# Turning the second norm's result with transposing DMAs instead of TensorE, in a fused RWKV and mixture-of-experts kernel

## The chip, the cores and the metric

The kernel runs on one core of a Trainium2 chip. The metric is the device time of one execution in microseconds (us); the kernel before took 418.02 us (median of three runs, 417.86 to 418.18). Engines are named as the profile names them: PE is TensorE's matmul, PEld its weight load, DVE is VectorE, ACT is ScalarE, POOL is GpSimd, SP is SyncE, which only issues DMAs here.

## The reference

Sixteen sequences of 128 tokens with 256 channels, so 2,048 tokens. A gated RWKV mix is added to `x`, the result is layer-normalised once more (the "second norm"), and a mixture of 32 experts, with a router over the same normalised tokens, is added to it:

```python
x = x + tanh(g_xattn[0]) * wkv(time_decay, time_first, layernorm(x), ctx_2048)
x = x + tanh(g_ffn[0]) * moe(layernorm(x), gate_weight, gate_up_proj, down_proj, layer_alpha)
# moe: logits = xn @ gate_weight.T; softmax; top 8 of 32; drop weights below 0.05; renormalise
#      out = sum over experts e of (silu(xn @ Wg[e].T) * (xn @ Wu[e].T)) @ Wd[e].T * combine[:, e]
```

## The kernel before

**Tiles.** Tokens are handled as eight pairs of sequences (256 tokens each; pair `p` counts from 0) and as four groups of 512 tokens (two pairs each). The experts' 96 inner channels are cut into 24 slices of 4 channels for each of 32 experts, so that one "unit" is 128 hidden rows for 512 tokens; 4 groups by 24 slices make 96 units. For each unit TensorE does 18 matmuls of 128x512: gate (6), up (6) and down (6). There are six because each operand is held as two 16-bit parts, `hi` and `lo` with `lo = value - hi`, and three products of parts are added for each of two halves of the contraction.

**The order.** All engines have their order written out by hand in one loop over `m` from -8 to 95. In step `m`, TensorE does gate and up of unit `m + 6` and down of unit `m`. The RWKV work and the norms of group `g` are spread over steps of the group before; `pair_at(m, two, even, odd)` says in which step pair 2, an even pair or an odd pair has its turn. Counted from `base(g) = 24g - 30`, before the change, an odd pair has its second norm at step 21, its turn at 22, its low part at 23, and the router's matmuls for its group come at step 24; an even pair has them at 13, 14, 15 (pair 2: 15, 16, 17) and 24.

**The second norm of a pair.** `pe_natural` (L824) turns the residual result, kept with channels on partitions, to tokens on partitions, in the PSUM bank `ps_h`. DVE or ACT take sums over it. `act_norm2` (L373) writes the normalised pair `xn2` in SBUF, as 32-bit numbers with tokens on partitions. `pe_normalised` (L853) turns it back by four TensorE transposes of 128x128 into `ps_h`. `act_x_high` (L378) copies that as 16-bit to `xn_hi`, and `dve_x_low` (L633) subtracts it, giving `xn_lo`. Both have channels on partitions, as gate, up and the router's `pe_logits` (L863) want them. Pair 0 has a path of its own (`pe_first_normalised`), and the change does not touch it.

**Queues.** SP's queue holds all large loads (`load_weights` L274 for 24 slices through a ring of four, `load_pair` for x, ctx and xT) and the output's DMAs (L301), in order; each may wait on a semaphore and holds up those behind it.

Of the kernel before, what the change touches and what calls it, by code (L numbers as in the profile page):

```python
# [6 lines left out]
F16 = mybir.dt.float16  # L7
ALU = mybir.AluOpType
# [3 lines left out]
P = 128  # L12
# [57 lines left out]
def rwkv_moe_kernel(nc, x, xt, ctx, params, gate_wt, weights, out):  # L70
    with ExitStack() as st:
# [35 lines left out]
        dev1, dev2 = sb("dev1", [P, NP, PAIR, 1]), sb("dev2", [P, NP, PAIR, 1])  # L107
        unread = sb("unread", [P, PAIR, C], F16)

        par = sb("par", [P, 8])  # L110
        gate_w = sb("gate_w", [P, KH, NE])
        gate_hi = sb("gate_hi", [P, KH, NE], F16)
# [49 lines left out]
        ctx_loaded = [sem(f"ctx_loaded{p}") for p in range(NP)]  # L162
        xt_loaded = [sem(f"xt_loaded{p}") for p in range(NP)]
        w_loaded = [sem(f"w_loaded{i}") for i in range(WRING)]
        consts_set, ident_ready = sem("consts_set"), sem("ident_ready")
        u_ready, rate_ready, keep_ready = sem("u_ready"), sem("rate_ready"), sem("keep_ready")
        lam_ready, gates_ready, gate_split = sem("lam_ready"), sem("gates_ready"), sem("gate_split")
# [77 lines left out]
        def low_at(m):  # L245
# [2 lines left out]
                    return j  # L248
            return None

        block = st.enter_context(nc.Block())


# [17 lines left out]
        def load_weights(sp, j):  # L271
            if j >= WRING:
                wait_low(sp, j - WRING)
            sp.dma_start(w_stage[:, j % WRING, :], weights[j]).then_inc(w_loaded[j % WRING], 16)  # L274

        @block.sync
        def _(sp):
            load_x(sp, 0)
            load_x(sp, 1)
            load_ctx(sp, 0)  # L280
            load_ctx(sp, 1)
            load_weights(sp, 0)
            load_xt(sp, 0)
            load_weights(sp, 1)
            load_xt(sp, 1)
            load_weights(sp, 2)
            load_weights(sp, 3)
            load_pair(sp, 2)
            load_pair(sp, 3)
            for j in range(4, 12):  # L290
                load_weights(sp, j)
            load_pair(sp, 4)
            load_pair(sp, 5)
            for j in range(12, NJ):
                load_weights(sp, j)
            load_pair(sp, 6)
            load_pair(sp, 7)
            for g in range(NG):
                for m in range(KH):
                    sp.wait_ge(evac_ready, KH * g + m + 1)  # L300
                    sp.dma_start(out[g, :, m, :], xT[:, m, g * GTOK:(g + 1) * GTOK]).then_inc(out_done, 16)  # L301
            sp.wait_ge(out_done, 16 * KH * NG)


# [61 lines left out]

        def act_norm2(act, p):
            act.wait_ge(nm2_ready, p + 1)
            if p >= 2:
                act.wait_ge(xnT_ready, p - 1)  # L370
            nat = tail_at(p).rearrange("p (s c) -> p s c", c=C)
            for i in range(PAIR):
                nc.scalar.activation(xn2[:, p % 2, i, :], nat[:, i, :], ACT.Identity,  # L373
                                     bias=nm2[:, p, i, :], scale=rs2[:, p, i, :]).then_inc(xn2_ready, 1)

        def act_x_high(act, p):
            act.wait_ge(xnT_ready, p + 1)
            nc.scalar.copy(xn_hi[:, :, tokens(p)],  # L378
                           normed_at(p).rearrange("p (k t) -> p k t", k=KH)).then_inc(xh_ready, 1)

        def act_first_x_low(act):
            act.wait_ge(xd_ready, 1)
# [26 lines left out]
        def _(act):  # L409
# [52 lines left out]
            for m in range(-OPEN, NU):  # L462
                if (g := routed_at(m, 0)) is not None:
                    act_route_exp(act, g)
                if (p := pair_at(m, None, 1, 8)) is not None and p > 3:
                    act_exp(act, p)
                if m == -6:
                    weight_high(act, 10)
                if (g := routed_at(m, 3)) is not None:
                    act_comb(act, g)  # L470
                if (d := projected_at(m)) is not None:
                    act_silu(act, d)
                if m == -6:
                    act_ctx(act, 2)
                if m == -4:
                    act_comb(act, 0)
                if (n := cast_at(m)) is not None:
                    act_high(act, n)
                if (p := pair_at(m, 15, 13, 21)) is not None:
                    act_norm2(act, p)  # L480
                if (p := pair_at(m, 16, 14, 22)) is not None:
                    act_x_high(act, p)
                if (p := pair_at(m, 13, 10, None)) is not None:
                    act_stats2(act, ch, p)
                if (p := pair_at(m, None, -1, 6)) is not None:
                    act_ctx(act, p)
                if (p := pair_at(m, None, -7, -5)) is not None and p > 3:
                    act_sums1(act, ch, p)
                    act_squares1(ch, p)
                if (p := pair_at(m, None, -1, 0)) is not None and p > 3:  # L490
                    act_norm1(act, p)
                if OPEN + 3 <= m + 10 < NJ:
                    weight_high(act, m + 10)
# [137 lines left out]
        def dve_x_low(dve, p):  # L631
            dve.wait_ge(xh_ready, p + 1)
            nc.vector.tensor_tensor(xn_lo[:, :, tokens(p)], tail_at(p).rearrange("p (k t) -> p k t", k=KH),  # L633
                                    xn_hi[:, :, tokens(p)], ALU.subtract).then_inc(xl_ready, 1)

        def over(a, n):
            return a.broadcast_to([P, BG, n])

# [59 lines left out]
        def _(dve):  # L698
# [55 lines left out]
            for m in range(-OPEN, NU):  # L754
                if (g := routed_at(m, 0)) is not None:
                    dve_route_logits(dve, ch, g)
                if (p := pair_at(m, 17, 15, 23)) is not None:
                    dve_x_low(dve, p)
                if m == -4:
                    dve_h(dve, 0)  # L760
                    dve_h(dve, 1)
# [41 lines left out]
        def pe_keys(pe, p):  # L803
            if p > 3:
                pe.wait_ge(below_ready, p // 2)
                pe.wait_ge(comb_ready, p // 2 if p % 2 else p // 2 - 1)
                pe.wait_ge(xl_ready, p // 2 * 2)
            keys = keys_at(p).rearrange("p (k s t) -> p k s t", k=KH, t=T)
            for i in range(PAIR):
                pe.wait_ge(xn1_ready, PAIR * p + i + 1)  # L810
                for kh in range(KH):
                    last = nc.tensor.transpose(keys[:, kh, i, :], xn1[:, p % 2, i, kh * P:(kh + 1) * P], ident[:])  # L812
            last.then_inc(kT_ready, 1)

        def pe_natural(pe, p):
            pe.wait_ge(x2_ready, p + 1)
            if p >= 2:
                pe.wait_ge(xl_ready, p)
                pe.wait_ge(F_ready, KH * (p + 2 if p % 2 == 0 else p + 1))
            nat = tail_at(p).rearrange("p (s c) -> p s c", c=C)  # L820
            for i in range(PAIR):
                for kh in range(KH):
                    at = (PAIR * p + i) * T
                    last = nc.tensor.transpose(nat[:, i, kh * P:(kh + 1) * P], xT[:, kh, at:at + T], ident[:])  # L824
            last.then_inc(nat_ready, 1)
# [19 lines left out]
        def by_half(bank):  # L845
            return bank.rearrange("p (k s t) -> p k s t", k=KH, t=T)

        def pe_normalised(pe, p):
            pe.wait_ge(xn2_ready, PAIR * (p + 1))
            xnT = by_half(tail_at(p))  # L850
            for i in range(PAIR):
                for kh in range(KH):
                    last = nc.tensor.transpose(xnT[:, kh, i, :], xn2[:, p % 2, i, kh * P:(kh + 1) * P], ident[:])  # L853
            last.then_inc(xnT_ready, 1)

        def pe_logits(pe, p):
            pe.wait_ge(xl_ready, p // 2 * 2 + 2)
            for i in range(PAIR):
                b = PAIR * p + i
                tok = slice(b * T, (b + 1) * T)  # L860
                for kh in range(KH):
                    for k, (xx, gw) in enumerate(((xn_hi, gate_hi), (xn_lo, gate_hi), (xn_hi, gate_lo))):
                        last = nc.tensor.matmul(ps_lg[:, b % BG, :], xx[:, kh, tok], gw[:, kh, :],  # L863
                                                start=(kh == 0 and k == 0), stop=(kh == KH - 1 and k == 2))
            last.then_inc(lg_ready, 1)
# [62 lines left out]
        def gate(pe, d):  # L928
            for n in units_of(d):
                if n < NJ:  # L930
                    wait_low(pe, n)
            bank = gate_bank(pe, d)
            if d >= 2 * DOUBLES:
                g = d // NJ
                if d % NJ == 0:
                    pe.wait_ge(xl_ready, PAIR * (g + 1))
                last = project(d, slice(g * GTOK, (g + 1) * GTOK), 0, bank)
            else:
                for i, n in enumerate(units_of(d)):
                    last = project(n, tokens_of(d), 0, bank[:, i * PTOK:(i + 1) * PTOK])  # L940
            last.then_inc(gate_done, 1)
# [44 lines left out]
        def _(pe):  # L986
# [19 lines left out]
            up(pe, 2)  # L1006
            gate(pe, 3)
            up(pe, 3)
            pe_normalised(pe, 1)
            pe_keys(pe, 2)  # L1010
            first_high(pe, 4)
            pe.wait_ge(gate_split, 1)
# [4 lines left out]
            for m in range(-OPEN, NU):  # L1017
# [6 lines left out]
                    pe_comb(pe, g)  # L1024
                if (p := pair_at(m, 13, 10, 19)) is not None:
                    pe_natural(pe, p)
                if (p := pair_at(m, 16, 14, 22)) is not None:
                    pe_normalised(pe, p)
                if m > -OPEN and (d := projected_at(m)) is not None:
                    gate(pe, d)  # L1030
                    if m == -4:
# [42 lines left out]
```

## Time and profile before

| | |
|---|---|
| median of three runs | 418.02 us (417.86 to 418.18) |
| profiled execution, its own time | 417.77 us |
| its span, first to last instruction | 416.0 us |
| granted TensorE clock | 1.000 of full |
| PE busy | 406.6 us, 98% of the span |
| DVE busy | 304.5 us, 73% |
| ACT busy | 206.9 us, 50% |
| POOL busy | 37.8 us, 9% |
| read from and written to HBM | 15.77 MB, 2.10 MB |

A busy time adds up the time in which an engine had an instruction running. On TensorE the instructions overlap in their pipeline, so one's duration is not what it adds to the queue: that is read from the distance between starts.

### The profile page before, as it was taken

How to read it: one execution, taken by the hardware profiler on the slowest of the kernel's cores; microseconds unless marked ns; L12 is line 12 of the kernel's file. 1: busy time of each engine (PE TensorE's matmuls, PEld its weight loads, DVE VectorE, ACT ScalarE, POOL GpSimd, SP SyncE). 2: the span in 40 equal slices, each digit the busy share in tenths (PEclk: the TensorE clock that was granted, in tenths of full speed). 3: DMA queues.
4: the chain of work that ended last, by engine and by line, in shares of the span. 5: the costliest groups of instructions: out<-in, count | busy, mean ns of one | idle time of the engine just before them, and what ended most of it. 6: DMA issues, size and time to landing. Idle time of an engine off the chain costs nothing.

```text
span 416.0 us, 5779 instructions
## 1 busy us (share of the span) xinstructions
PE 406.6 (98%) x2126; PEld 204.5 (49%) x2126; DVE 304.5 (73%) x550; ACT 206.9 (50%) x394; POOL 37.8 (9%) x58
## 2 busy tenths in 40 slices
PE   7799999999999999999999999999999999999996
PEld 5488744444454444444454444444454444444442
DVE  5999999999768896696558897688557464454455
ACT  5898674776394364426477264332444323223232
POOL 3353002242000001001100000000100000000000
PEclk9999999999999999999999999999999999999999
DMA  7938203245000100000000010000000010000001
GB/s 241 335 119 265 71 0 111 81 135 170 1 2 0 50 2 0 2 0 1 2 0 2 0 52 0 1 2 0 1 2 0 2 50 2 0 0 2 1 0 52
DMA packets 11453, 18.24 MB, mean 44 GB/s; under 512 B 1184, under 2 KB 7328, under 8 KB 11424
## 3 DMA queue, kind: packets, MB, share of 16 engines
q1 hardware_dynamic: 11136, 17.83, 12.9%
q8 instruction: 17, 0.28, 0.3%
q14 instruction: 12, 0.10, 0.1%
q10 hardware_dynamic: 288, 0.04, 0.1%
HBM read 15.77 MB, written 2.10 MB: 43 GB/s over the span
## 4 chain that ended last, share of the span: by engine, by line
PE 91%; DVE 6%; ACT 1%; DMA 1%; issue 0%; POOL 0%; DVEq 0%
PE ps_acc L978 30%; PE ps_up L901 29%; PE ps_gate L901 29%; DVE G L620 2%; DVE G L606 1%; PE ps_h L824 1%; DMA x_nat<-in_x 1%; PE ps_h L853 1%; DVE G L611 1%; PE ps_h L863 1%; DVE st L568 1%; PE ps_h L873 0%; PE ps_h L812 0%; DVE G L624 0%; DVE xT L629 0%
## 5 line engine op out<-in xcount | busy, mean ns | idle before, releaser
L399 ACT ACTIVATE hidden<-ps_gate 128x512 f32<-128x512 f32 x96 | 57.2, 596 | 177.9 <-PE ps_gate L901 177.8
L679 DVE TENSOR_TENSOR hidden<-hidden,ps_up 128x512 f32<-128x512 f32 x96 | 65.7, 685 | 94.7 <-PE ps_up L901 84.4
L901 PE MATMUL ps_gate<-xn_hi,w_hi 128*128 128x512 f16 (+1 forms) x204 | 74.3, 364 | 0.3 <-ACT hidden L399 0.3
L901 PE MATMUL ps_up<-xn_hi,w_hi 128*128 128x512 f16 (+1 forms) x204 | 74.3, 364 | 0.0
L901 PE MATMUL ps_up<-xn_hi,w_lo 128*128 128x512 f16 (+1 forms) x204 | 74.3, 364 | 0.0
L901 PE MATMUL ps_up<-xn_lo,w_hi 128*128 128x512 f16 (+1 forms) x204 | 74.3, 364 | 0.0
L901 PE MATMUL ps_gate<-xn_lo,w_hi 128*128 128x512 f16 (+1 forms) x204 | 74.3, 364 | 0.0
L901 PE MATMUL ps_gate<-xn_hi,w_lo 128*128 128x512 f16 (+1 forms) x204 | 74.3, 364 | 0.0
L978 PE MATMUL ps_acc<-h_hi,w_hi 128*128 128x512 f16 x192 | 72.8, 379 | 0.2 <-DVE h_lo L523 0.2
L978 PE MATMUL ps_acc<-h_lo,w_hi 128*128 128x512 f16 x192 | 72.8, 379 | 0.0
L978 PE MATMUL ps_acc<-h_hi,w_lo 128*128 128x512 f16 x192 | 72.8, 379 | 0.0
L686 DVE TENSOR_TENSOR hidden<-hidden,comb 128x512 f32<-128x512 f32 x96 | 65.9, 687 | 1.3
L523 DVE TENSOR_TENSOR h_lo<-hidden,h_hi 128x512 f16<-128x512 f32 x96 | 65.6, 684 | 0.8 <-ACT h_hi L406 0.7
L406 ACT CAST h_hi<-hidden 128x512 f16<-128x512 f32 x96 | 58.5, 610 | 6.8 <-DVE hidden L686 6.8
L978 PEld LDWEIGHTS ps_acc<-h_hi,w_hi 128*128 128x128 f16 x192 | 18.8, 98 | 23.5 <-DVE h_lo L523 1.3
L901 PEld LDWEIGHTS ps_up<-xn_lo,w_hi 128*128 128x128 f16 x204 | 20.0, 98 | 21.1
L901 PEld LDWEIGHTS ps_up<-xn_hi,w_lo 128*128 128x128 f16 x204 | 20.0, 98 | 21.1
L901 PEld LDWEIGHTS ps_up<-xn_hi,w_hi 128*128 128x128 f16 x204 | 20.0, 98 | 21.1
L901 PEld LDWEIGHTS ps_gate<-xn_hi,w_lo 128*128 128x128 f16 x204 | 19.9, 98 | 21.1
L978 PEld LDWEIGHTS ps_acc<-h_hi,w_lo 128*128 128x128 f16 x192 | 18.8, 98 | 22.6
L978 PEld LDWEIGHTS ps_acc<-h_lo,w_hi 128*128 128x128 f16 x192 | 18.8, 98 | 22.2
L620 DVE RECIPROCAL G<-G 128x256 f32<-128x256 f32 x16 | 28.1, 1754 | 2.2 <-DVE F L598 0.2
(153 smaller groups left out, 379.3 us busy)
## 6 DMA issues: line engine op xcount, KB each, us to landing
w_stage<-in_weights SPq DMA_DIRECT2D x24, 384.0 KB, 3.0
x_nat<-in_x SPq DMA_DIRECT2D x8, 256.0 KB, 4.2
ctxT<-in_ctx SPq DMA_DIRECT2D x8, 256.0 KB, 5.2
xT<-in_xt SPq DMA_DIRECT2D x8, 256.0 KB, 5.5
out_y<-xT SPq DMA_DIRECT2D x8, 256.0 KB, 2.0
gate_w<-in_gate ACTq DMA_DIRECT2D x1, 32.0 KB, 2.9
par<-in_params ACTq DMA_DIRECT2D x1, 4.0 KB, 2.4
```

The costliest lines, as they stand in the source:

```text
L399: nc.scalar.activation(hidden_of(d), bank_of(ps_gate[:, d % 2, :], d), ACT.Silu, scale=GU_UNSCALE).then_inc(silu_ready, 1)
L406: nc.scalar.copy(h_hi[:, n % SRING, :], hidden[:, n % HRING, :]).then_inc(hh_ready, 1)
L523: nc.vector.tensor_tensor(h_lo[:, n % SRING, :], hidden[:, n % HRING, :], h_hi[:, n % SRING, :], ALU.subtract).then_inc(hl_ready, 1)
L568: last = nc.vector.bn_stats(st_[:, i, :], src[:, i, :])
L606: ch.link(nc.vector.tensor_tensor_scan(flat(G[:, kh]), flat(lam[:, kh]), flat(F[:, p % 2, kh]), 0.0, ALU.mult, ALU.add))
L611: ch.link(nc.vector.scalar_tensor_tensor(now, now, c_in[:, kh:kh + 1], F[:, p % 2, kh, :, 1:], ALU.mult, ALU.add))
L620: ch.link(nc.vector.reciprocal(den, den))
L679: nc.vector.tensor_tensor(h, h, bank_of(ps_up[:, d % 3, :], d), ALU.mult).then_inc(prod_ready, 1)
L686: nc.vector.tensor_tensor(h, h, comb[:, n // NJ % 2, :], ALU.mult).then_inc(h_ready, 1)
L824: last = nc.tensor.transpose(nat[:, i, kh * P:(kh + 1) * P], xT[:, kh, at:at + T], ident[:])
L901: last = nc.tensor.matmul(acc, w[:, n % NJ, col], xx[:, kh, tok], start=(kh == 0 and i == 0), stop=(kh == KH - 1 and i == 2))
L978: last = nc.tensor.matmul(ps_acc[:, m, :], w[:, j, col], h[:, n % SRING, :], start=(j == 0 and i == 0), stop=(j == NJ - 1 and i == 2), ski ...
```

## The change

For pairs 2 to 7 the split into two 16-bit parts is done before the turn, with tokens still on partitions, and the turn is made by DMAs. ACT writes `nat_hi`, a 16-bit copy of `xn2`, in the step of the norm itself (odd pairs 21, even 13, pair 2 15); DVE writes `nat_lo = xn2 - nat_hi` one step later (22, 14, 16), where it wrote `xn_lo` one step later still (23, 15, 17). SP then issues four transposing DMAs for a pair, two of `nat_hi` and two of `nat_lo`, each turning 128 tokens by 256 channels of 16-bit numbers (64 KB) straight into `xn_hi` or `xn_lo`. TensorE's four transposes, ACT's copy out of `ps_h` and DVE's subtraction out of `ps_h` go away for these six pairs. `pe_logits` and the first gate of each group wait for the DMAs of both pairs. Pair 1 keeps TensorE's turn.

On SP's queue, `turn_pair(2)` stands ahead of the load of the last weight slice, `turn_pair(3)` behind the loads of pairs 6 and 7, and the turns of later pairs behind the output DMAs of groups 0 and 1. Some waits that guarded `ps_h` by `xl_ready` now use `xn2_ready`.

```diff
+        def wait_tokens(eng, p):
+            if p < 2:
+                eng.wait_ge(xl_ready, p + 1)
+            else:
+                eng.wait_ge(xn_turned[p], 4 * 16)
...
+        def turn_pair(sp, p):
+            for part, ready, xn in ((nat_hi, nath_ready, xn_hi), (nat_lo, natl_ready, xn_lo)):
+                sp.wait_ge(ready, p - 1)
+                for i in range(PAIR):
+                    at = (PAIR * p + i) * T
+                    sp.dma_start_transpose(xn[:, :, at:at + T], part[:, p % 2, i, :]).then_inc(xn_turned[p], 16)
...
-            for j in range(12, NJ):
+            for j in range(12, NJ - 1):
                 load_weights(sp, j)
+            turn_pair(sp, 2)
+            load_weights(sp, NJ - 1)
             load_pair(sp, 6)
             load_pair(sp, 7)
+            turn_pair(sp, 3)
             for g in range(NG):
...
+                if g + 2 < NG:
+                    turn_pair(sp, 2 * g + 4)
+                    turn_pair(sp, 2 * g + 5)
...
         def act_norm2(act, p):
-            if p >= 2:
+            if p in (2, 3):
                 act.wait_ge(xnT_ready, p - 1)
+            elif p > 3:
+                act.wait_ge(natl_ready, p - 3)
...
+        def act_nat_high(act, p):
+            act.wait_ge(xn2_ready, PAIR * (p + 1))
+            if p > 3:
+                act.wait_ge(xn_turned[p - 2], 4 * 16)
+            nc.scalar.copy(nat_hi[:, p % 2], xn2[:, p % 2]).then_inc(nath_ready, 1)
...
                 if (p := pair_at(m, 15, 13, 21)) is not None:
                     act_norm2(act, p)
-                if (p := pair_at(m, 16, 14, 22)) is not None:
-                    act_x_high(act, p)
+                    act_nat_high(act, p)
...
+        def dve_nat_low(dve, p):
+            dve.wait_ge(nath_ready, p - 1)
+            if p > 3:
+                dve.wait_ge(xn_turned[p - 2], 4 * 16)
+            nc.vector.tensor_tensor(nat_lo[:, p % 2], xn2[:, p % 2], nat_hi[:, p % 2],
+                                    ALU.subtract).then_inc(natl_ready, 1)
...
-                if (p := pair_at(m, 17, 15, 23)) is not None:
-                    dve_x_low(dve, p)
+                if (p := pair_at(m, 16, 14, 22)) is not None:
+                    dve_nat_low(dve, p)
...
         def pe_logits(pe, p):
-            pe.wait_ge(xl_ready, p // 2 * 2 + 2)
+            wait_tokens(pe, p // 2 * 2)
+            wait_tokens(pe, p // 2 * 2 + 1)
...
                 if d % NJ == 0:
-                    pe.wait_ge(xl_ready, PAIR * (g + 1))
+                    wait_tokens(pe, PAIR * g)
+                    wait_tokens(pe, PAIR * g + 1)
...
-                if (p := pair_at(m, 16, 14, 22)) is not None:
-                    pe_normalised(pe, p)
```

## Rows read from the trace of the kernel before

**Rows 1.** The page: busy time, the granted clock, and the chain's shares by engine.

```profile
PE 406.6 (98%) x2126; PEld 204.5 (49%) x2126; DVE 304.5 (73%) x550; ACT 206.9 (50%) x394; POOL 37.8 (9%) x58
...
PEclk9999999999999999999999999999999999999999
...
PE 91%; DVE 6%; ACT 1%; DMA 1%; issue 0%; POOL 0%; DVEq 0%
```

**Rows 2.** Instruction groups: operation, count | busy us, mean ns | idle before, releaser.

```profile
L853 PE MATMUL ps_h<-ident,xn 128*128 128x128 f32 x28 | 4.2, 272 | 0.0
...
L406 ACT CAST h_hi<-hidden 128x512 f16<-128x512 f32 x96 | 58.5, 610 | 6.8 <-DVE hidden L686 6.8
L633 DVE TENSOR_TENSOR xn_lo<-ps_h,xn_hi 128x512 f16<-128x512 f32 x7 | 4.8, 683 | 0.3 <-ACT xn_hi L378 0.3
L523 DVE TENSOR_TENSOR h_lo<-hidden,h_hi 128x512 f16<-128x512 f32 x96 | 65.6, 684 | 0.8 <-ACT h_hi L406 0.7
```

**Rows 3.** PE's timeline: start us, duration, instruction; at turns and router matmuls.

```profile
83.99 0.60 PE L853 MATMUL ps_h<-ident,xn 128*128 128x128 f32 x4
...
108.18 0.60 PE L853 MATMUL ps_h<-ident,xn 128*128 128x128 f32 x4
108.61 0.38 PE L901 MATMUL ps_gate<-xn_hi,w_hi 128*128 128x512 f16 x1
...
116.38 0.18 PE L863 MATMUL ps_h<-gate_hi,xn_hi 128*128 128x32 f16 x1
...
310.18 0.18 PE L863 MATMUL ps_h<-gate_hi,xn_hi 128*128 128x32 f16 x1
```

**Rows 4.** PEld's timeline at 94 to 96 us; in brackets idle before, releaser.

```profile
94.63 0.10 PEld L978 LDWEIGHTS ps_acc<-h_hi,w_hi 128*128 128x128 f16 x1 [0.17 <-DVE h_lo L523]
95.96 0.48 PEld L824 LDWEIGHTS ps_h<-ident,xT 128*128 128x128 f32 x4 [0.21 <-DVE xT L629]
```

**Rows 5.** Engines' busy time in one stretch: PE, PEld, DVE, ACT, POOL, clock, DMA share, GB/s.

```profile
84.00:96.00 12.00, 12.00 (x59) 5.62 (x58) 11.75 (x16) 9.21 (x21) 5.14 (x5) 1.00 0.51 162
```

**Rows 6.** DVE's timeline around pair 3's residual, and its first later wait.

```profile
92.70 0.68 DVE L633 TENSOR_TENSOR xn_lo<-ps_h,xn_hi 128x512 f16<-128x512 f32 x1
93.30 0.68 DVE L679 TENSOR_TENSOR hidden<-hidden,ps_up 128x512 f32<-128x512 f32 x1
...
95.22 0.69 DVE L629 TENSOR_TENSOR xT<-G,xT 128x512 f32<-128x512 f32 x1
...
99.38 0.69 DVE L679 TENSOR_TENSOR hidden<-hidden,ps_up 128x512 f32<-128x512 f32 x1 [0.20 <-PE ps_up L901]
```

**Rows 7.** ACT's timeline: second norm of pairs 3 and 7, the last weight slice.

```profile
101.40 0.84 ACT L308 ACTIVATE w_hi<-w_stage 128x768 f16<-128x768 f32 x1
...
106.79 1.03 ACT L373 ACTIVATE xn<-ps_h,nm,rs 128x256 f32<-128x256 f32 x2
...
300.58 1.02 ACT L373 ACTIVATE xn<-ps_h,nm,rs 128x256 f32<-128x256 f32 x2
```

**Rows 8.** DVE's timeline: its last instruction of the step before the low part's.

```profile
109.23 0.69 DVE L686 TENSOR_TENSOR hidden<-hidden,comb 128x512 f32<-128x512 f32 x1
...
302.15 0.69 DVE L686 TENSOR_TENSOR hidden<-hidden,comb 128x512 f32<-128x512 f32 x1
```

**Rows 9.** DMA issues by target: count, KB each, median us from issue to landing.

```profile
w_stage<-in_weights SPq DMA_DIRECT2D x24, 384.0 KB, 3.0
...
xT<-in_xt SPq DMA_DIRECT2D x8, 256.0 KB, 5.5
out_y<-xT SPq DMA_DIRECT2D x8, 256.0 KB, 2.0
gate_w<-in_gate ACTq DMA_DIRECT2D x1, 32.0 KB, 2.9
```

**Rows 10.** SP's queue, timeline: start us, time of the issue, what is issued.

```profile
91.97 0.33 SPq L274 DMA_DIRECT2D w_stage<-in_weights  x1
...
95.30 0.61 SPq L269 DMA_DIRECT2D xT<-in_xt  x1
```

More of the change, by code:

```diff
@@ L108, in rwkv_moe_kernel @@
         unread = sb("unread", [P, PAIR, C], F16)
+        nat_hi, nat_lo = sb("nat_hi", [P, 2, PAIR, C], F16), sb("nat_lo", [P, 2, PAIR, C], F16)
         par = sb("par", [P, 8])
@@ L164, in rwkv_moe_kernel @@
         w_loaded = [sem(f"w_loaded{i}") for i in range(WRING)]
+        xn_turned = {p: sem(f"xn_turned{p}") for p in range(2, NP)}
+        nath_ready, natl_ready = sem("nath_ready"), sem("natl_ready")
         consts_set, ident_ready = sem("consts_set"), sem("ident_ready")
@@ L806, in pe_keys @@
                 pe.wait_ge(comb_ready, p // 2 if p % 2 else p // 2 - 1)
-                pe.wait_ge(xl_ready, p // 2 * 2)
+                pe.wait_ge(xn2_ready, PAIR * (p // 2 * 2))
             keys = keys_at(p).rearrange("p (k s t) -> p k s t", k=KH, t=T)
@@ L817, in pe_natural @@
             if p >= 2:
-                pe.wait_ge(xl_ready, p)
+                if p == 2:
+                    pe.wait_ge(xl_ready, 2)
+                else:
+                    pe.wait_ge(xn2_ready, PAIR * p)
                 pe.wait_ge(F_ready, KH * (p + 2 if p % 2 == 0 else p + 1))
@@ L846, in by_half, with pe_normalised @@
             return bank.rearrange("p (k s t) -> p k s t", k=KH, t=T)
-        def pe_normalised(pe, p):
-            pe.wait_ge(xn2_ready, PAIR * (p + 1))
-            xnT = by_half(tail_at(p))
+        def pe_normalised(pe):
+            pe.wait_ge(xn2_ready, PAIR * 2)
+            xnT = by_half(tail_at(1))
             for i in range(PAIR):
                 for kh in range(KH):
-                    last = nc.tensor.transpose(xnT[:, kh, i, :], xn2[:, p % 2, i, kh * P:(kh + 1) * P], ident[:])
+                    last = nc.tensor.transpose(xnT[:, kh, i, :], xn2[:, 1, i, kh * P:(kh + 1) * P], ident[:])
             last.then_inc(xnT_ready, 1)
         def pe_logits(pe, p):
-            pe.wait_ge(xl_ready, p // 2 * 2 + 2)
+            wait_tokens(pe, p // 2 * 2)
+            wait_tokens(pe, p // 2 * 2 + 1)
             for i in range(PAIR):
@@ L1008, in _ @@
             up(pe, 3)
-            pe_normalised(pe, 1)
+            pe_normalised(pe)
             pe_keys(pe, 2)
```

## The prediction

> **What bounds the kernel now.** I read the page's busy shares and chain first, then the instruction groups, then the timelines of each engine around the turns, last the DMA issues. The page shows TensorE busy 98% of the span at full granted clock, and 91% of the chain that ended last is PE [rows 1]. So a piece of PE work that goes away shortens the kernel by what it adds to PE's queue, as long as no other engine is then late. The reader has to see two more things. First, what a transpose adds: the group row gives 272 ns for one [rows 2], but in the timeline the four of a pair start at 108.18 and the next gate matmul starts at 108.61 [rows 3]; with starts taken to hundredths, the turn costs 0.44 us, 0.11 a transpose; pair 2's stands at 83.99. Second, where PE already waits for DVE: from 84 to 96 us DVE is busy 11.75 of 12.00 us [rows 5], and its first wait for PE after that comes at 99.38 [rows 6]. In this stretch PE's weight loads wait 0.17 us for `h_lo` and 0.21 us for pair 3's residual [rows 4]. DVE sets the pace there.
>
> **The change part by part.**
>
> TensorE's turns: six pairs times 0.44 us, 2.64 us, leave PE. For pairs 3 to 7 nothing else bounds PE at that place or after it, so 5 x 0.44 = 2.2 us comes off the end. Pair 2's 0.44 us at 84.0 is different: PE would come earlier to `h_lo` at 94.63 and to the residual at 95.96, and both are made by a DVE that has no slack to give [rows 4, 5, 6]. DVE's work in the stretch is unchanged (one subtraction, moved from 92.70 to about 88.9), so the residual that starts at 95.22 still does and PE starts on it at 96.0 as now. I count pair 2's gain as lost. The low part moved one step up also delays one `h_lo` by 0.6 us; the matmul that reads it starts at about 90.9, so at most about 0.3 us of waiting comes there, again ahead of the point where DVE holds PE anyway. It costs nothing at the end; if DVE did not hold PE, it would be those 0.3 us.
>
> ACT: a copy from PSUM becomes one from SBUF of the same size, which `h_hi`'s row has at 610 ns [rows 2]. It moves into the step of the norm. ACT is at 50% [rows 1], and the step has some 3.9 us for about 2.6 us of work; nothing. DVE: 683 ns becomes, by `h_lo`'s row with the same operands, 684 ns [rows 2]; nothing.
>
> Waits on `ps_h`: `pe_keys` and `pe_natural` wait for the norm in place of the low part, which comes earlier. Nothing in either direction, since PE has no wait there now.
>
> SP's queue, pair 2's turn: it is ready at about 84.1 (high) and, behind DVE's saturated step, 89.6 (low). The load behind it, weight slice 23, was issued at 91.97 only because its buffer came free then [rows 10]. ACT reads that slice at 101.40 [rows 7], and such a load lands in 3.0 us [rows 9]. So there are 6.4 us of slack behind four DMA issues; nothing. If each turn blocked the queue for 2.6 us, the issue would come at about 99 and ACT would be half a microsecond late, in a stretch where ACT has idle time. The loads of pairs 6 and 7 behind are read some 20 steps later. Even pairs' own turns have about 30 us until the router's matmuls (84.1 to 116); they are hidden in every case I consider.
>
> **The disputed step: odd pairs.** Pairs 3, 5 and 7 have two steps. The normalised pair is written by 107.8 [rows 7] and the high copy adds 0.6, so `nat_hi` stands at 108.4. DVE's last instruction of the step starts at 109.23, a follower of this kind comes 0.6 us behind (92.70 to 93.30 [rows 6]), so `nat_lo` runs from 109.8 to 110.5; for pair 7 from 302.8 to 303.4, with `nat_hi` at 302.2 [rows 7, 8]. The router's matmuls start at 116.38 and 310.18 [rows 3], less the 0.44 us of this pair's own turn: 115.94 and 309.74. So the four DMAs have 7.5 us from the high part and 5.4 us (pair 3) or 6.3 us (pairs 5 and 7) from the low part. PE is in order: behind the waiting logits stand the next gate, up and down, and everything else waits for those.
>
> No transposing DMA is in this trace. Bounds: if four of them overlap as plain DMAs do, the low pair is issued by 110.5 + 2 x 0.33 = 111.2 and lands 2.0 to 3.0 us later (`out_y` 2.0 for 256 KB, `gate_w` 2.9 for 32 KB in small pieces, weights 3.0) [rows 9, 10], at 114.2 at the latest: 1.7 us early. If instead each starts when the one before has landed, at D us each, they need 4D against 7.5: 0.5 us late per group at D = 2.0, 4.5 us late at D = 3.0. I take the overlapping case, because this queue already overlaps: between 91.97 and 95.30 it issues seven DMAs of 256 and 384 KB, about 0.6 us apart, while one such as `xT` takes 5.5 us to land [rows 9, 10]; and 64 KB is a quarter of what lands in 2.0 us.
>
> The Trainium skill is weighed here in sentences of their own. Advanced Engine Details and Errata, section X-Bar Transpose (TRN2), says that transposing DMAs go as fast as regular ones, which would be my overlapping case, 2.2 us gained. VectorE: DVE Perf Modes, section The three transpose paths, gives 1,309 ns for a 128x128 block by DMA; with the eight blocks of a pair one behind the other that would be 10.5 us, 3.0 us late in each of three groups, and an end 6.8 us later than now. No row here shows which holds.
>
> **Sum.** 417.77 - 2.2 = 415.6 us for the profiled execution; the median lies 0.25 us above it, so 415.8 us (span about 413.8).
>
> **Rivals.**
>
> *Turns one after another (slower).* Place: the router's wait of groups 1, 2 and 3. Price: 3 x (4D - 7.5) - 2.2 us; it is slower once 4D passes 8.2 us, D above 2.06. At D = 2.5 it is 7.5 - 2.2 = 5.3 us more, 423.3; at 3.0, 429.3. For it: each turn moves 2-byte elements between partitions, no plain DMA here does, and the 32 KB in small pieces took 2.9 us. Against it: bytes are few.
>
> *Just late.* D = 2.0, or partly overlapping: 3 x 0.5 - 2.2, 0.7 us less, 417.3; from 416.3 to 418.5.
>
> *Pair 2's gain kept.* Needs a DVE that is not the bound from 84 to 96: 418.02 - 2.64 = 415.4. Against it, the 11.75 busy us and the two waits.
>
> *Transposes cost their full duration.* 24 x 0.272 = 6.5 us less, 411.5. The starts 0.44 us apart speak against it. TensorE: Matmul & The Clock Gate, Part 4, names about 275 ns for a transpose in a kernel, which agrees with the duration and would give the same 6.6 us, but not with the distance between starts.
>
> **How the numbers follow.** Hidden turns with pair 2's gain lost 0.47 (415.8, its own range 415.5 to 416.3); pair 2's gain kept 0.07; full duration 0.01; just late 0.12, of which 0.04 still ends over 0.2% faster and 0.08 within 0.2%; one after another 0.33. 0.2%, 0.84 us, is about what a measurement of this kernel can tell from no change. That gives faster 0.59, same 0.08, slower 0.33. The range begins under 415.4, at 415.2, and reaches into the slow case to D of about 2.8, 427; above that I leave about 0.12, below about 0.03.
>
> **What would show each step.** Right: no L853 matmuls after 80 us but 24 transposing DMAs on SP's queue; no PE wait before the L863 matmuls; a gate start that follows a down at the old turns 0.22 us later; the residual's wait near 96 us grown from 0.21 to about 0.6 us; ACT and DVE busy times as before. Wrong: PE idle in front of L863 at 116, 213 and 310 us by the same amount three times, released by a DMA; a transposing DMA that takes over 2 us while its neighbours stand still; `w_hi` of slice 23 waiting for its load; or PE waits for `h_lo` where there were none, if the DMAs slowed DVE's reads.

## The result and the profile after

The changed kernel takes 415.55 us (median of six runs, 415.42 to 415.69) against 417.95 us (six runs, 417.72 to 418.18): ratio 0.9944, interval 0.9931 to 0.9956. That is 2.40 us, 0.57% faster. The span fell from 416.0 to 413.7 us, and TensorE's granted clock is full in both.

The page of the changed kernel, as [rows 1]:

```profile
span 413.7 us, 5770 instructions
PE 404.2 (98%) x2102; PEld 201.5 (49%) x2102; DVE 304.9 (74%) x550; ACT 207.8 (50%) x394; POOL 38.2 (9%) x58
...
xn_hi<-nat_hi SPq DMA_TRANSPOSE x12, 2.4
xn_lo<-nat_lo SPq DMA_TRANSPOSE x12, 2.4
```

PE has 24 matmuls less. The new DMAs land 2.4 us after their issue. The low and high parts by group, as [rows 2]:

```profile
L672 DVE TENSOR_TENSOR nat_lo<-xn,nat_hi 128x512 f16<-128x512 f32 x6 | 4.1, 685 | 0.0
L412 ACT CAST nat_hi<-xn 128x512 f16<-128x512 f32 x6 | 3.7, 618 | 0.2
```

PE's timeline where pair 3's turn stood and at the router's first matmuls, as [rows 3]:

```profile
107.84 0.38 PE L1022 MATMUL ps_acc<-h_hi,w_lo 128*128 128x512 f16 x1
108.06 0.38 PE L944 MATMUL ps_gate<-xn_hi,w_hi 128*128 128x512 f16 x1
...
115.83 0.18 PE L906 MATMUL ps_h<-gate_hi,xn_hi 128*128 128x32 f16 x1
...
307.88 0.18 PE L906 MATMUL ps_h<-gate_hi,xn_hi 128*128 128x32 f16 x1
```

The gate follows the down matmul by 0.22 us, where before the transposes made it 0.65 us. The down matmul before the turn in the kernel before:

```profile
107.96 0.38 PE L978 MATMUL ps_acc<-h_hi,w_lo 128*128 128x512 f16 x1
```

No wait stands in front of the router. SP's queue, the turns of pairs 2 and 3:

```profile
88.41 2.56 SPq L293 DMA_TRANSPOSE xn_hi<-nat_hi  x2
91.01 2.53 SPq L293 DMA_TRANSPOSE xn_lo<-nat_lo  x2
93.59 0.58 SPq L285 DMA_DIRECT2D w_stage<-in_weights  x1
...
108.37 2.49 SPq L293 DMA_TRANSPOSE xn_hi<-nat_hi  x2
110.90 2.54 SPq L293 DMA_TRANSPOSE xn_lo<-nat_lo  x2
```

Here the surprise shows: two DMAs hold the queue 2.5 us, 1.25 us each, where a plain one holds it 0.33 to 0.6. The last of pair 3 is issued at about 112.2 and lands by 114.6, 1.2 us ahead of the router at 115.83. Pair 7 has less to spare: its last is issued at 304.6 and lands by 307.0, 0.9 us ahead of the router at 307.88. The waits of PE's weight load between 84 and 96 us, as [rows 4]:

```profile
90.75 0.10 PEld L1022 LDWEIGHTS ps_acc<-h_hi,w_hi 128*128 128x128 f16 x1 [0.69 <-DVE h_lo L555]
94.58 0.10 PEld L1022 LDWEIGHTS ps_acc<-h_hi,w_hi 128*128 128x128 f16 x1 [0.26 <-DVE h_lo L555]
95.91 0.20 PEld L866 LDWEIGHTS ps_h<-ident,xT 128*128 128x128 f32 x2 [0.29 <-DVE xT L661]
```

PE's weight load reaches pair 3's residual at 95.91 (95.96 before): pair 2's 0.44 us is gone into waits. Nearly all of it goes in the first, as the distance between PE's starts shows, before and after:

```profile
90.69 0.38 PE L901 MATMUL ps_up<-xn_hi,w_lo 128*128 128x512 f16 x1
90.91 0.38 PE L978 MATMUL ps_acc<-h_hi,w_hi 128*128 128x512 f16 x1
...
90.19 0.38 PE L944 MATMUL ps_up<-xn_hi,w_lo 128*128 128x512 f16 x1
90.76 0.39 PE L1022 MATMUL ps_acc<-h_hi,w_hi 128*128 128x512 f16 x1 [0.20 <-DVE h_lo L555]
```

The changed kernel is 0.50 us ahead until 90.19; the next start comes 0.57 us later in place of 0.22, and the lead is 0.15 us. The two later waits take another 0.02 us.

I call the stretch from the first full gate after the opening (44.03 before, 43.96 after) to the wait for `h_lo` in the last unit (404.77, now 402.47) the steady part. It shortened from 360.74 to 358.51 us, by 2.23 us, which is 5 x 0.44 to within 0.05; the remaining 0.07 of the span's 2.3 lies in the opening.

### The profile page after: what moved, and what is told of

The parts are those of the page before. It is cut to its first block, busy times and chain, and to the rows that moved or that the text cites. A ratio compares the mean times of both kernels' runs of the same rounds, so it can differ in the third digit from the quotient of the medians.

```text
span 413.7 us, 5770 instructions
## 1 busy us (share of the span) xinstructions
PE 404.2 (98%) x2102; PEld 201.5 (49%) x2102; DVE 304.9 (74%) x550; ACT 207.8 (50%) x394; POOL 38.2 (9%) x58
## 4 chain that ended last, share of the span: by engine, by line
PE 81%; DVE 11%; issue 3%; ACT 3%; DMA 2%; POOL 1%; DVEq 0%
PE ps_acc L1022 26%; PE ps_gate L944 26%; PE ps_up L944 26%; DVE hidden L718 2%; DVE G L638 2%; DVE h_lo L555 2%; DVE G L652 1%; DVE w_lo L711 1%; DVE G L643 1%; DMA w_stage<-in_weights 1%; POOL w_lo L550 1%; DMA x_nat<-in_x 1%; PE ps_h L866 1%; PE ps_h L906 1%; DVE F L630 1%
## 5 line engine op out<-in xcount | busy, mean ns | idle before, releaser
L944 PEld LDWEIGHTS ps_gate<-xn_hi,w_hi 128*128 128x128 f16 x204 | 19.9, 98 | 19.8 <-issue 0.6
```

Of the source, the lines that this page charges most:

```text
L944: last = nc.tensor.matmul(acc, w[:, n % NJ, col], xx[:, kh, tok], start=(kh == 0 and i == 0), stop=(kh == KH - 1 and i == 2))
```

## The experiments

**1. The price of a turn on PE.**

```diff
+                if (p := pair_at(m, 16, 14, 22)) is not None:
+                    pe_normalised(pe, p)
...
```

> The changed kernel with TensorE's 24 transposes of pairs 2 to 7 put back at their old steps; their result in the PSUM bank is read by nothing, and the DMAs still deliver the tokens. It prices the turn on TensorE alone. Theory (a turn adds 0.44 us to PE's queue, five of six count): 415.55 + 2.2 = 417.8 us, as before the change; if the transposing DMAs themselves slowed anything, it would end above 418.0. Rival (a transpose costs its full 272 ns): 415.55 + 6.5 = 422.1 us.

Measured: 417.78 us against 417.81 before, ratio 1.0001 (0.9992 to 1.0009). The steady part is 360.74 us again. The whole gain goes when the transposes come back, and 24 DMA turns beside them cost nothing. The full-duration rival (422.1) falls.

**2. Pair 2 by TensorE, pairs 3 to 7 by DMA.**

```diff
-            turn_pair(sp, 2)
...
+                if pair_at(m, 16, None, None) is not None:
+                    pe_normalised(pe, 2)
...
```

> The changed kernel with pair 2 alone turned by TensorE again, its high and low parts at their old steps. Theory (DVE sets the pace from 84 to 96 us, so pair 2's 0.44 us was lost): 415.5 to 415.6 us, no difference to the changed kernel. Rival (pair 2's turn was worth as much as the others): 416.0 us.

Measured: 416.06 us, ratio 0.9959 (0.9946 to 0.9973). The time is the rival's. The trace is not: the last unit's `h_lo` wait stands at 402.49 (402.47 in the changed kernel), and the steady part is 358.56 us against 358.51. These are SP's last instruction groups at the end of the program (min/median/max ns, first and last start), first in this kernel:

```profile
L71 SPq COMPARE_BRANCH  x1: 33/33/33, 413.3 to 413.3; - x1
L71 SPq DRAIN  x1: 70/70/70, 413.8 to 413.8; - x1
```

and then in the changed kernel:

```profile
L71 SPq COMPARE_BRANCH  x1: 33/33/33, 413.3 to 413.3; - x1
L71 SPq DRAIN  x1: 13/13/13, 413.5 to 413.5; - x1
```

Both reach the branch at 413.3; the 0.3 to 0.4 us come after it, in SP's end of program. So PE lost 0.05 us and not 0.44 by turning pair 2, as the theory has it, but the expected time missed by 0.5 us through something that is not in the work. What it is was not tried.

**3. Pair 2 alone by DMA, all others by TensorE.**

```diff
-            turn_pair(sp, 3)
...
-                if g + 2 < NG:
-                    turn_pair(sp, 2 * g + 4)
-                    turn_pair(sp, 2 * g + 5)
...
```

> The kernel before with pair 2 alone turned by DMAs. Theory: 417.9 us as before, PE waiting 0.4 us longer in all for DVE between 90 and 96 us. Rival (0.44 us gained): 417.5 us.

Measured: 417.72 us against 417.81, ratio 0.9998 (0.9990 to 1.0007). The waits at 90.76, 94.58 and 95.91 us are those of the changed kernel (0.68, 0.26, 0.29). The steady part is 360.68 us against 360.74 before. Pair 2's turn by itself gains nothing that shows.

**4. Pair 2's low part on POOL.**

```diff
+                if pair_at(m, 15, None, None) is not None:
+                    pool.wait_ge(nath_ready, 1)
+                    nc.gpsimd.tensor_tensor(nat_lo[:, 0], xn2[:, 0], nat_hi[:, 0], ALU.subtract).then_inc(natl_pool, 1)
...
```

> The changed kernel with the low part of pair 2 made by POOL, which idles until 85.8 us there, instead of DVE, so DVE has one 0.68 us subtraction less in the stretch where it sets the pace. Theory: pair 2's 0.44 us comes back and with it some of the waits that were there before: 415.0 us (414.9 to 415.1), the PE waits at 90.8 and 94.6 us gone. Rival (DVE is not what holds PE there): 415.55 us. A third: POOL's subtraction slows DVE's, and half or all of the gain is eaten.

Measured: 416.05 us, ratio 0.9948 (0.9935 to 0.9961), but from 415.19 to 416.88; in the profiled execution the clock fell to 0.83 between 20 and 30 us, ahead of the place in question, and everything came 1.6 us later. The steady part took 403.83 - 45.56 = 358.27 us, against 358.51 in the changed kernel: 0.24 us came back. The waits that were forecast to go did not: that at 90.8 us fell from 0.69 to 0.44 us, that at 94.6 stayed at 0.26. DVE beside POOL's subtraction:

```profile
86.55 1.05 DVE L562 TENSOR_TENSOR h_lo<-hidden,h_hi 128x512 f16<-128x512 f32 x1
```

The same instruction takes 0.68 us elsewhere. POOL's subtraction runs from 85.89 for 1.16 us beside it. So the third case fits: 0.37 us of DVE's 0.60 are eaten where the two engines work side by side, and PE's place moved by the 0.23 that was left. It is one row: the DVE instruction just before, which also overlaps POOL's but reads one operand from PSUM, kept its 0.68 us. The median decides nothing here.

**5 and 6. Two and four more turns ahead of the low part of odd pairs,** into a spare tile (`EXTRA` is 2, then 4):

```diff
+                if p % 2 and part is nat_hi:
...
+                    for k in range(EXTRA):
+                        sp.dma_start_transpose(spare[:, k], part[:, p % 2, k % 2, :]).then_inc(spare_turned, 16)
...
```

> The changed kernel with two more transposing DMAs of the high part into a spare tile, between the high and the low turns of pairs 3, 5 and 7. In the changed kernel's profile a turn's last DMA is issued at 112.2 and lands by 114.6 us against the router's start at 115.8, so 1.2 us is to spare (0.9 for pair 7), and each DMA holds SP's queue 1.25 us. Theory (the queue's issue time sets the turn): 2.5 us more, 1.2 to 1.6 us late in each of three groups, 415.55 + 4.1 = 419.6 us. Rival (turns overlap freely, the issue time is no limit): 415.6 us. Rival (each starts when the one before has landed, 2.4 us): 415.55 + 3 x 3.6 = 426 us.

Measured: 422.75 us, ratio 1.0113 (1.0096 to 1.0130), 3.1 us over the forecast. The router's first matmul in the three groups:

```profile
118.27 0.18 PE L917 MATMUL ps_h<-gate_hi,xn_hi 128*128 128x32 f16 x1 [1.32 <-DMA xn_lo<-nat_lo]
215.70 0.18 PE L917 MATMUL ps_h<-gate_hi,xn_hi 128*128 128x32 f16 x1 [1.25 <-DMA xn_lo<-nat_lo]
314.16 0.18 PE L917 MATMUL ps_h<-gate_hi,xn_hi 128*128 128x32 f16 x1 [2.28 <-DMA xn_lo<-nat_lo]
```

The first two wait 1.2 to 1.3 us, as forecast (1.2 to 1.6): the queue's issue time sets the turn. The third is 1.0 us later still, since its DMAs held the queue longer:

```profile
304.26 2.89 SPq L296 DMA_TRANSPOSE xn_hi<-nat_hi  x2
307.20 3.14 SPq L301 DMA_TRANSPOSE spare_turn<-nat_hi  x2
310.39 2.53 SPq L296 DMA_TRANSPOSE xn_lo<-nat_lo  x2
```

Such longer issues stand two to four times in every trace in which all of pairs 4 to 7 are turned by four DMAs or more, pair 4's high turn among them each time; why was not tried. And after that wait the clock fell (columns as in [rows 5], the granted clock is 0.54):

```profile
314.00:316.50 2.50, 2.34 (x29) 1.27 (x30) 0.58 (x2) 0.84 (x2) 0.00 (x0) 0.54 0.00 0
```

It was back soon, as the distance between starts shows, 0.43 us before the first of these and 0.22 after the second:

```profile
317.31 0.54 PE L955 MATMUL ps_up<-xn_hi,w_hi 128*128 128x512 f16 x1
317.68 0.38 PE L955 MATMUL ps_up<-xn_lo,w_hi 128*128 128x512 f16 x1
317.90 0.38 PE L955 MATMUL ps_up<-xn_hi,w_lo 128*128 128x512 f16 x1
```

Seven matmuls came late, 1.4 us in sum. The three waits are 4.85 us, and each wait costs some 0.16 us beyond what its row says (experiment 7 has the same without any loss of clock); together 6.7 us, and the steady part grew by 6.75.

> The same with four more turns. Theory: 5.0 us more, 3.7 to 4.1 us late in each of three groups, 415.55 + 11.6 = 427.1 us. Rival (free overlap): 415.6 to 417 us.

Measured: 435.48 us, ratio 1.0411 (1.0376 to 1.0446). The three waits are 3.90, 3.82 and 4.75 us, 12.5 in sum, near the forecast 11.6. The time rose by 19.9 us (from 415.59, the changed kernel's median in experiment 9). Nearly all the rest is clock, shown on experiment 8.

**7. The low part one step later, where it stood before.**

```diff
-                if (p := pair_at(m, 16, 14, 22)) is not None:
+                if (p := pair_at(m, 17, 15, 23)) is not None:
                     dve_nat_low(dve, p)
```

> The changed kernel with DVE's low part one step later, where it stood before the change (steps 17, 15, 23). Theory: the low part of an odd pair is ready some 3.4 us later, its two DMAs take 1.25 + 2.4 us, so they land 1.7 us after the router wants them, three times: 415.55 + 5.1 = 420.6 us. Rival (the step up was not needed): 415.5 us.

Measured: 419.56 us, ratio 1.0038 (1.0023 to 1.0053), 4.0 us over the changed kernel where 5.1 was forecast. For pair 3:

```profile
112.94 0.69 DVE L672 TENSOR_TENSOR nat_lo<-xn,nat_hi 128x512 f16<-128x512 f32 x1
113.65 2.46 SPq L293 DMA_TRANSPOSE xn_lo<-nat_lo  x2
...
117.40 0.18 PE L906 MATMUL ps_h<-gate_hi,xn_hi 128*128 128x32 f16 x1 [1.20 <-DMA xn_lo<-nat_lo]
```

The waits are 1.20, 1.17 and 1.15 us, 3.5 in sum, and the clock stays full. The steady part grew by 4.0 us, so each costs some 0.16 us more than its row says. This run also shows where pair 2's gain goes when the low part is not in the way at 90.8 us; the first wait of PE in the stretch is now at the `h_lo` that the prediction named:

```profile
94.27 0.38 PE L944 MATMUL ps_up<-xn_hi,w_lo 128*128 128x512 f16 x1
94.80 0.39 PE L1022 MATMUL ps_acc<-h_hi,w_hi 128*128 128x512 f16 x1
```

0.53 us in place of 0.22. Without the step up of the low part, the change would have made the kernel slower.

**8. Turns of 128x128.**

```diff
...
+                    for kh in range(KH):
+                        sp.dma_start_transpose(xn[:, kh, at:at + T],
+                                               part[:, p % 2, i, kh * P:(kh + 1) * P]).then_inc(xn_turned[p], 16)
...
```

> The changed kernel with each DMA cut in two, eight turns of 128x128 for a pair instead of four of 128x256. If the issue time goes with the size: 0.62 us each, the same 5.0 us for a pair, 415.6 us. If it is fixed per DMA: 1.25 us each, 10.0 us for a pair, 5.0 us more and 3.7 to 4.1 us late three times, 427 us.

Measured: 434.29 us, ratio 1.0383 (1.0351 to 1.0416). SP's queue for pair 3, then PE's first wait and two starts behind it:

```profile
108.44 4.94 SPq L294 DMA_TRANSPOSE xn_hi<-nat_hi  x4
113.42 5.05 SPq L294 DMA_TRANSPOSE xn_lo<-nat_lo  x4
...
119.76 0.18 PE L908 MATMUL ps_h<-gate_hi,xn_hi 128*128 128x32 f16 x1 [3.70 <-DMA xn_lo<-nat_lo]
...
121.21 0.63 PE L946 MATMUL ps_gate<-xn_hi,w_lo 128*128 128x512 f16 x1
121.64 0.63 PE L946 MATMUL ps_gate<-xn_hi,w_hi 128*128 128x512 f16 x1
```

Half the size, 1.23 us each all the same. The windows behind the wait (columns as in [rows 5]):

```profile
119.70:123.00 3.30, 3.24 (x31) 1.61 (x32) 0.58 (x2) 1.59 (x2) 0.00 (x0) 0.50 0.00 0
123.00:126.00 3.00, 3.00 (x9) 1.07 (x8) 0.21 (x1) 2.82 (x5) 0.00 (x0) 0.55 0.00 0
126.00:134.00 8.00, 8.00 (x40) 3.90 (x39) 7.20 (x28) 4.89 (x8) 0.00 (x0) 1.00 0.01 2
```

After 3.7 us of waiting PE works at its lower level (granted clock 0.50, that is 1.2 GHz) until about 125.8 us: some 12 matmuls come 0.43 us apart instead of 0.22, about 2.6 us more. After the other two waits (3.90 and 4.14 us) the same costs 2.4 and 2.3 us. Three waits of 11.7 us in sum, 7.3 us of slow matmuls and three times 0.16 make 19.5; the profiled span rose by 19.7.

**9 to 12. Better versions, beside the changed kernel on the same chip.**

> The changed kernel itself, as the measure for the three others on the same chip: 415.5 us.

Measured: 415.59 us (415.45 to 415.64), ratio 0.9946 (0.9933 to 0.9958).

```diff
-                if (p := pair_at(m, 16, 14, 22)) is not None:
+                if (p := pair_at(m, 20, 14, 22)) is not None:
                     dve_nat_low(dve, p)
...
-            turn_pair(sp, 2)
             load_weights(sp, NJ - 1)
             load_pair(sp, 6)
             load_pair(sp, 7)
+            turn_pair(sp, 2)
```

> The changed kernel with the low part of pair 2 made four steps later (step 20 instead of 16), behind pair 3's residual, and its turn behind the loads on SP's queue. It is not needed before 115.8 us, and in steps 16 to 18 DVE sets the pace. Theory: DVE has 0.6 us less ahead of the residual, PE's three waits of 90.8, 94.6 and 95.9 us vanish or shrink, and pair 2's 0.44 us comes back: 0.5 to 0.6 us under the changed kernel, 414.9 to 415.1 us. Rival (DVE is not what holds PE there): no difference.

Measured: 415.10 us, 0.49 less than the changed kernel, ratio to the kernel before 0.9942 (0.9929 to 0.9954). Four of the five runs lie from 415.05 to 415.19, the fifth at 416.52; the steady part is 358.12 us, 0.39 less than the changed kernel's. Pair 3's residual on DVE's timeline:

```profile
94.57 0.69 DVE L661 TENSOR_TENSOR xT<-G,xT 128x512 f32<-128x512 f32 x1
```

and the stretch of [rows 5]:

```profile
84.00:96.00 12.00, 12.00 (x59) 5.68 (x58) 11.75 (x16) 9.22 (x21) 5.00 (x5) 1.00 0.54 158
```

The residual starts at 94.57 instead of 95.16, and between 72 and 402 us no wait of PE is left. In the changed kernel PE was busy 11.80 us of that stretch. This is the fastest kernel of the study.

```diff
...
+                sp.dma_start_transpose(xn[:, p].rearrange("p k (s t) -> p (k s) t", t=T),
+                                       part[:, p % 2].rearrange("p k s c -> p (k s c)")).then_inc(xn_turned[p], 16)
...
```

> The changed kernel with one DMA of 128x512 for each part of a pair, two per pair in place of four; the token tiles are laid out pair by pair, so a group's moving operand is two runs of 256 columns. Theory (issue time fixed per DMA): 1.25 us each, a pair's turn done 2.5 us sooner, the end unchanged at 415.5 us because the turn was already hidden. Rival (issue time goes with columns above 256): 2.5 us each, and no change either. If the two-run operand slows TensorE, the matmul starts would lie over 0.216 us apart.

Measured: 415.81 us, ratio 0.9952 (0.9940 to 0.9965). Pair 3's two DMAs:

```profile
108.44 1.22 SPq L300 DMA_TRANSPOSE xn_hi<-nat_hi  x1
110.49 1.19 SPq L300 DMA_TRANSPOSE xn_lo<-nat_lo  x1
```

They are four times the size of experiment 8's and hold the queue as long. Not every one lands as soon: pair 4's high turn takes 4.1 us to land where 2.4 to 2.5 is usual. The span is 413.7 us, as the changed kernel's, and the matmuls stay 0.216 us apart; the 0.2 us that the median is higher lie outside the profiled span and were not explained.

> The two edits before together. Theory: as with the later low part alone, 414.9 to 415.1 us.

Measured: 415.34 us, ratio 0.9949 (0.9935 to 0.9962), 0.47 us under experiment 11 and 0.24 us over experiment 10. The steady part is 358.13 us, as experiment 10's, so that edit gives all of the gain, and experiment 11's part costs the same 0.2 us or so outside the profiled span.

## Why the prediction held, step by step

**What a turn adds.** 0.44 us, not 4 x 272 ns. The steady part lost 2.23 us, and experiment 1 gave it back whole. This was the term that mattered most, and the distance between starts gave it.

**Pair 2 gains nothing.** Right in the sum, and in its cause, the busy DVE: PE reaches the residual hardly earlier than before (by 0.05 us), and experiments 3 and 10 show it from both sides, the first with no gain, the second with 0.49 us once DVE is relieved. Wrong in the place. I had put most of the loss at the residual, whose wait would grow to 0.6 us, and at most 0.3 us at the `h_lo` of 90.9; measured, the residual's wait grew from 0.21 to 0.29, and 0.35 of the 0.44 us went at 90.76, where the low part that moved up is in the way of `h_lo`. With the low part one step later (experiment 7) the loss is at 94.8 us, so DVE takes the gain at whichever place comes first. Experiment 2's total spoke against this step, its trace for it.

**ACT and DVE at no cost.** 618 and 685 ns against 610 and 684 taken. Right.

**Odd pairs are hidden.** Right, but the term under it was mis-sized. I took 0.33 us for an issue, from a plain DMA; a transposing one holds SP's queue 1.25 us. The turn therefore was set by the queue, four issues back to back and a landing of 2.4, 6.2 us in all, and not by the low part alone. Of the 1.7 us to spare that I counted with the slowest landing, 1.2 were there for pair 3, 0.9 for pair 7, and 0.4 for pair 7 in the trace of experiment 9, where one issue took 2.2 us. So the DMAs do go one after another, as the slower rival had it, but at a pace of 1.25 us and not of a landing each: 3 x 1.25 + 2.4 is under the 7.5 us there were, and its break-even was 8.2. That the turn stayed hidden with an issue almost four times what I took is luck in part: the room was there, but I had not kept it for that. How near the other side was, experiment 7 shows: with the low part one step later the kernel is slower than before.

The Trainium skill, Advanced Engine Details and Errata, section X-Bar Transpose (TRN2), says that transposing DMAs are as fast as regular ones; the trace agrees as far as landing goes: 2.4 us for 64 KB, beside 2.1 for `out_y` with 256 KB. The time in the queue differs, 1.25 us beside 0.33 to 0.6. The Trainium skill, VectorE: DVE Perf Modes, section The three transpose paths, gives 1,309 ns for a 128x128 block by DMA. That is near the 1.25 us that I measured for an issue, but here it is the price of one DMA and not of each block, as I had reckoned with eight blocks: experiments 8 and 11 have it the same from 32 KB to 128 KB.

**The price of being late.** I counted it in a straight line, 3 x (4D - 7.5). Experiments 5, 6 and 8 show where this is wrong: waits of 1.15 to 1.32 us left the clock full, one of 2.28 us was followed by a stretch at the lower level that cost another 1.4 us, and those of 3.70 us and more cost another 2.0 to 2.6 us each. For D at 2.5, three waits of 2.5 us, the rival's 423.3 us was too low by some 4 us (an estimate, three times the 1.4 of experiment 5), and the upper end of my range with it.

**SP's queue.** The load of the last weight slice was issued at 93.59 instead of 91.97 and ACT read it at 101.29, as before (101.40). Hidden, as said, though the turns took 5.1 us of the queue and not 1.3. The high turn itself went out at 88.41 and not at 84.1, right behind the load of slice 22 that was issued at 88.04.

## What to carry to other kernels

Price a short TensorE instruction by the distance to the next start, and count it only where no other engine holds TensorE shortly behind it; where one does, give that engine air first (here by moving one subtraction that nobody waits for). Before moving a transpose to DMAs, count the issues of its queue: few large ones beat many small ones, and the last issue plus a landing has to fit ahead of the first reader. Keep more than a microsecond in hand, because an issue here took up to 1.3 us more than usual and a TensorE wait of 2.28 us or more was paid for again in clock.

## What was not expected of the hardware

A transposing DMA holds SP's queue 1.1 to 1.35 us as a rule, with a median of 1.19 to 1.25, whether it turns 128x128, 128x256 or 128x512 16-bit numbers, and lands 2.4 us after its issue; now and then one holds it up to 2.5 us. With two DMAs a pair (experiments 11 and 12) none held it over 1.35 us, but single ones took 4.1 to 5.8 us to land. One DVE subtraction was 1.05 us long instead of 0.68 beside one of POOL's. After TensorE had waited 2.28 us or longer, it worked at half clock (0.50 to 0.54 granted) for 3 to 6 us; after waits of 1.3 us it did not.
